# The order in which two weight tensors are loaded and turned, and the banks they are turned in

**Trace summary.** The page is one execution under the profiler, slowest core; times in us unless marked ns, Lnnn a source line. Parts: engine busy times, 40 slices in busy tenths (PEclk is TensorE's granted clock), DMA queues, the critical chain, the costliest instruction groups (busy, mean ns, idle before and its releaser), DMA issues.

```text
span 693.2 us, 10582 instructions
## 1 busy us (share of the span) xinstructions
PE 670.3 (97%) x2757; PEld 494.8 (71%) x2757; DVE 591.0 (85%) x2025; ACT 368.6 (53%) x1088; POOL 422.7 (61%) x396
## 2 busy tenths in 40 slices
PE   3899899999999999999999999999999999999998
PEld 3857676777777777777778777777776777778583
DVE  7669999999999999999992799989999999999300
ACT  2446364675656555756560464666465655656202
POOL 6457987737888787558885488545453545555400
PEclk8899999999999999999999999999999999999899
DMA  8723332002333310013331120002222212000000
GB/s 164 285 49 79 83 82 73 2 1 74 91 79 81 88 43 4 0 50 79 80 88 47 44 69 4 2 17 77 81 79 77 72 39 79 1 0 2 0 1 0
DMA packets 31274, 39.27 MB, mean 57 GB/s; under 512 B 11256, under 2 KB 16525, under 8 KB 30958
## 3 DMA queue, kind: packets, MB, share of 16 engines
q1 hardware_dynamic: 25280, 36.66, 17.9%
q0 software_dynamic: 4352, 1.12, 2.0%
q10 hardware_dynamic: 1582, 0.82, 0.8%
HBM read 10.09 MB, written 0.00 MB: 15 GB/s over the span
## 4 chain that ended last, share of the span: by engine, by line
PE 82%; DVE 12%; DMA 3%; issue 1%; SPq 1%; ACT 0%; DVEq 0%; ACTq 0%
PE y_ps L477 19%; PE y_ps L478 18%; PE y_ps L479 18%; PE acc L459 12%; DVE prod L779 7%; PE z_ps L493 5%; PE g_ps L486 4%; DMA g_sum<-in_L_rec_W 2%; PE y_ps L601 2%; DVE x_tail L753 1%; DVE z L757 1%; SPq L332 1%; DMA rep<-in_tbl 1%; DVE w_tail L717 1%; PE y_ps L542 1%
## 5 line engine op out<-in xcount | busy, mean ns | idle before, releaser
L779 DVE SCALAR_TENSOR_TENSOR prod<-y_ps,x_p,prod 128x128 f32<-128x128 f32 x1600 | 435.4, 341 | 35.7 <-PE y_ps L479 32.3
L930 ACT ACTIVATE prod<-y_ps,x_p 128x128 f32<-128x128 f32 x768 | 219.0, 368 | 245.4 <-PE y_ps L479 242.7
L477 PE MATMUL y_ps<-w_head,x_head 128*128 128x512 f32 (+1 forms) x640 | 301.3, 471 | 6.3 <-DVE prod L779 6.3
L478 PE MATMUL y_ps<-w_tail,x_head 128*128 128x512 f32 (+1 forms) x640 | 249.8, 390 | 0.0
L479 PE MATMUL y_ps<-w_head,x_tail 128*128 128x512 f32 (+1 forms) x640 | 248.8, 389 | 0.0
L388 POOL TENSOR_TENSOR prod<-prod 128x896 f32<-128x896 f32 x64 | 135.9, 2124 | 163.4 <-DVE prod L779 162.9
L378 POOL DMA_INDIRECT emb<-in_tbl,idx x136 | 136.9, 1007 | 50.6 <-issue 30.2
L477 PEld LDWEIGHTS y_ps<-w_head,x_head 128*128 128x128 f32 x640 | 120.4, 188 | 61.7 <-DVE prod L779 25.4
L478 PEld LDWEIGHTS y_ps<-w_tail,x_head 128*128 128x128 f32 x640 | 120.6, 188 | 42.1 <-issue 20.1
L479 PEld LDWEIGHTS y_ps<-w_head,x_tail 128*128 128x128 f32 x640 | 120.2, 188 | 26.1
L459 PE MATMUL acc<-z_ring,w_tiles 128*128 128x512 f32 x192 | 97.8, 593 | 0.0
(11 more groups left out here) (99 smaller groups left out, 324.5 us busy)
## 6 DMA issues: line engine op xcount, KB each, us to landing
rep<-x_sb SPq DMA_DIRECT2D x273, 78.0 KB
g_sum<-in_L_rec_W SPq DMA_DIRECT2D x2, 2496.0 KB, 12.6
rep<-x_sb SPq DMA_DIRECT2D x46, 64.0 KB
emb<-in_tbl,idx POOLq DMA_INDIRECT x136, 2.7
rep<-x_sb SPq DMA_DIRECT2D x90, 22.0 KB
rep<-x_sb SPq DMA_DIRECT2D x15, 58.0 KB
rep<-in_W_top SPq DMA_DIRECT2D x1, 768.0 KB, 4.7
z_ring<-in_L_rec_W SPq DMA_DIRECT2D x1, 760.5 KB, 5.1
```

Of the source, the lines that this page charges most:

```text
L477: pe.matmul(dst, head, wh, start=True, stop=False)
L478: pe.matmul(dst, head, wt, start=False, stop=False)
L779: nc.vector.scalar_tensor_tensor(lane, src, x0_scalar(t, j), lane, ALU.mult, ALU.add).then_inc(dve_done, 1)
L930: nc.scalar.activation(prod[:, t % 2, i], y_ps[(t * BANKS + k) % SLOTS][:, m * H:(m + 1) * H], ACT.Copy, scale=x0_scalar(t, j)).then_inc(a ...
```

**Starting point.**

- time, median of 3 runs: 695.62 us (694.57 to 696.34)
- profiled execution, its own time: 695.06 us
- its span in the trace: 693.2 us
- mean granted TensorE clock: 0.988 of full speed
- TensorE matmul busy: 670.3 us, 97%
- VectorE busy: 591.0 us, 85%
- GpSimd busy: 422.7 us, 61%
- ScalarE busy: 368.6 us, 53%
- chain that ended last, by engine: PE 82%, DVE 12%, DMA 3%

**Computes.**

```python
e = jnp.stack([tbl_0[ids[:, 0]], ..., tbl_38[ids[:, 38]]], axis=1)       # (512, 39, 16)

def _cin_layer(X0, Xi, W, b):
    H = W.shape[0]                                                        # 128
    F0_, Fi = (X0.shape[1], Xi.shape[1])                                  # 39, then 39 or 128
    Wr = W.reshape(H, F0_, Fi)
    return jnp.einsum('hjk,bjd,bkd->bhd', Wr, X0, Xi) + b[None, :, None]

Xi = X0
res = []
for W, b in Ws:                                                           # W0 128x1521, W1 and W2 128x4992
    Xi = _cin_layer(X0, Xi, W, b)
    res.append(Xi.sum(axis=2))
z = jnp.concatenate(res, axis=1)
h = jnp.maximum(jnp.concatenate([z, dense_ctx], axis=1) @ W_top1 + b_top1, 0.0)
h = jnp.maximum(h @ W_top2 + b_top2, 0.0)
y = h @ W_top3
```

**Change tried.** W1 is loaded ahead of W2, and the small constant loads go behind both. The turns go W1 groups 0 to 3, then W1 4, W2 0, W1 5, W2 1 and so on, and the last W2 groups in a row. W2's groups use two other banks, `turn_x0` and `acc0`; the small tables' products use two banks where they had three. The first two of these products stand ahead of W0's turns on TensorE. The turns of the embedding stand behind the wait for all weight copies. The matrices `pick` are made by ScalarE behind W0's copies, where VectorE made them ahead of W0's staging.

```diff
-        turns = ([("hot", a, b_) for a, b_ in hot_turns] + [("w0", a, b_) for a, b_ in w0_turns] + [("w2", a, b_) for a, b_ in w_turns]
-                 + [("w1", a, b_) for a, b_ in w_turns])
-
-        FIRST_LATE = len(turns) - LATE
+        turns = [("hot", a, b_) for a, b_ in hot_turns] + [("w0", a, b_) for a, b_ in w0_turns]
+        FIRST_W = len(turns)
+        LAST_W0 = FIRST_W - 1
+
+        turns += [("w1", a, b_) for a, b_ in w_turns[0:SLOTS]]
+        for i in range(W_TURNS):
+            if SLOTS + i < W_TURNS:
+                turns.append(("w1", *w_turns[SLOTS + i]))
+            turns.append(("w2", *w_turns[i]))
+        turn_banks, users = [], {}
+
+        old_group = []
+        for g, (kind, _, _) in enumerate(turns):
+            others = sum(x[0] == "w2" for x in turns[:g])
+            i = SLOTS + others % 2 if kind == "w2" else (g - others) % SLOTS
+            turn_banks.append((*y_ps, turn_x0, acc0)[i])
+            old_group.append(users[i] if i in users else None)
+            users[i] = g
 
         def turn_bank(g):
-            return (g_ps, z2_ps)[g - FIRST_LATE] if g >= FIRST_LATE else y_ps[g % SLOTS]
+            return turn_banks[g]
...
+            sp.wait_ge(ld_small, 16 * LOADS * len(SMALL))
+            sp.dma_start(w1_raw, w1).then_inc(ld_w1, 16)
+            sp.dma_start(w2_raw, w2).then_inc(ld_w2, 16)
             sp.dma_start(b1_rows[:], b1.unsqueeze(0).to_broadcast([P, H])).then_inc(ld_const, 16)
             sp.dma_start(mask[:], mask_in).then_inc(ld_const, 16)
             for i, b_ in enumerate((b0, b1, b2)):
                 sp.dma_start(bias[:, i:i + 1], b_.rearrange("(p o) -> p o", o=1)).then_inc(ld_const, 16)
-
-            sp.wait_ge(ld_small, 16 * LOADS * len(SMALL))
-            sp.dma_start(w2_raw, w2).then_inc(ld_w2, 16)
-            sp.dma_start(w1_raw, w1).then_inc(ld_w1, 16)
...
-            small_ps = (acc0, g_ps, z2_ps)
+            small_ps = (g_ps, z2_ps)
...
+            pe.wait_ge(ld_small, 16 * LOADS * len(SMALL))
+            for i in range(len(small_ps)):
+                pick_rows(i)
             pe.wait_ge(w0_staged, W0_PIECES + 1)
-            for g in range(HOT_TURNS, HOT_TURNS + W0_TURNS):
+            for g in range(HOT_TURNS, FIRST_W):
                 turn_weights(g)
-
-            pe.wait_ge(w0_tailed, 1)
-
-            pe.wait_ge(ld_small, 16 * LOADS * len(SMALL))
-            ahead = len(small_ps) + 2
-            for i in range(ahead):
+            for i in range(len(small_ps), len(SMALL_GROUPS) - 2):
                 pick_rows(i)
-            pe.wait_ge(ld_w2, 16)
-            first = HOT_TURNS + W0_TURNS
-            for g in range(W_TURNS):
-                turn_weights(first + g)
-                if g % 2 == 1 and ahead < len(SMALL_GROUPS):
-                    pick_rows(ahead)
-                    ahead += 1
             pe.wait_ge(ld_w1, 16)
-            for g in range(first + W_TURNS, FIRST_LATE):
+            for g in range(FIRST_W, len(turns)):
+                kind, a, b_ = turns[g]
+                if (kind, a) == ("w2", 0):
+                    pe.wait_ge(ld_w2, 16)
                 turn_weights(g)
+
+                if g - FIRST_W in (1, 3):
+                    pick_rows(len(SMALL_GROUPS) - 2 + (g - FIRST_W) // 2)
...
+
+            pe.wait_ge(w_copied, len(turns))
+            pe.wait_ge(w_tailed, W_TURNS)
             for q in range(PARTS):
                 turn_emb(0, q)
             pe.wait_ge(x0_first, PARTS)
-
-            pe.wait_ge(w_copied, FIRST_LATE)
-            pe.wait_ge(w_tailed, W_TURNS - LATE)
...
-            dve.wait_ge(ld_ident, 16)
-            for b_, runs in enumerate(REP_RUNS[0:1 + SPREAD]):
-                for row, field, n in runs:
-                    nc.vector.tensor_copy(pick[:, b_, row:row + n], ident[0:ROWS_X0, field:field + n]).then_inc(pick_made, 1)
-
             dve.wait_ge(ld_w0, 16)
...
-            for g in range(FIRST_LATE):
-                if turns[g][0] == "w1" and turns[g - 1][0] == "w2":
+            for g in range(FIRST_W):
+                copy_turned(g)
+            act.wait_ge(ld_ident, 16)
+            for b_, runs in enumerate(REP_RUNS[0:1 + SPREAD]):
+                for row, field, n in runs:
+                    nc.scalar.activation(pick[:, b_, row:row + n], ident[0:ROWS_X0, field:field + n],
+                                         ACT.Copy).then_inc(pick_made, 1)
+            for g in range(FIRST_W, len(turns)):
+                if g == FIRST_W + SLOTS:
                     wrap(0)
                 copy_turned(g)
             copy_first(0)
```

More of the change, by code:

```diff
@@ L88 @@
 SPREAD = 5
-LATE = 0
 HOLD = 4
@@ L415, in turn_weights @@
                 kind, a, b_ = turns[g]
-                if SLOTS <= g < FIRST_LATE:
-                    old = g - SLOTS
+                old = old_group[g]
+                if old is not None:
                     pe.wait_ge(w_copied, old + 1)
-                    wait(pe, w_tailed, sum(x[0] == "w1" for x in turns[:old + 1]))
+                    if turns[old][0] == "w1":
+                        pe.wait_ge(w_tailed, sum(x[0] == "w1" for x in turns[:old + 1]))
+                    if old == LAST_W0:
+                        pe.wait_ge(w0_tailed, 1)
                 rows = turn_rows(kind, a)
@@ L451, in l0_product @@
                 if t == S:
+                    if s == 0:
+                        pe.wait_ge(w0_tailed, 1)
                     pe.wait_ge(z_tailed, s + 1)
@@ L561, in _ @@
                     spread_rows(SLOTS + t)
-            pe.wait_ge(w_copied, len(turns))
-            pe.wait_ge(w_tailed, W_TURNS)
             pe.wait_ge(x0_made, 2)
@@ L682, in _ @@
                 nc.vector.tensor_tensor(dst, diagonal(NF * j + k, n), diagonal(NF * k + j, n), ALU.add).then_inc(w0_staged, 1)
-            dve.wait_ge(w_copied, HOT_TURNS + W0_TURNS)
-            nc.vector.tensor_tensor(w0_stack[STACK:2 * STACK], turn_bank(HOT_TURNS + W0_TURNS - 1)[0:STACK, 0:P],
-                                    w0_stack[0:STACK].bitcast(F32), ALU.subtract).then_inc(w0_tailed, 1)
             def keep_row(i):
@@ L695, in keep_row @@
                     masked[:, i % 3, 0:n * LOD].rearrange("p (f d l) -> p f l d", f=n, l=LO),
-                    (acc0, g_ps, z2_ps)[i % 3][:, 0:n * LOD].rearrange("p (f l d) -> p f l d", f=n, l=LO),
+                    (g_ps, z2_ps)[i % 2][:, 0:n * LOD].rearrange("p (f l d) -> p f l d", f=n, l=LO),
                     lo_mask[:, group_at(i)].unsqueeze(3).to_broadcast(shape), ALU.mult).then_inc(small_masked, 1)
@@ L710, in _ @@
                 sum_rows(i - 1)
+                if i == 3:
+                    dve.wait_ge(w_copied, FIRST_W)
+                    nc.vector.tensor_tensor(w0_stack[STACK:2 * STACK], turn_bank(LAST_W0)[0:STACK, 0:P],
+                                            w0_stack[0:STACK].bitcast(F32), ALU.subtract).then_inc(w0_tailed, 1)
             sum_rows(len(SMALL_GROUPS) - 1)
```

**Estimate beforehand.** The prediction took one chain of waits in the first 40 us, up to the spread products, to bound the change. 695.6 + 3.9 for their later start - 0.5 for earlier loads gave near 699; forecast 699.1 us, between 696.3 and 703.0.

**Effect.** Run time stayed within half a per cent, up by 0.46%.

The changed kernel took 700.08 us (median of 10), the kernel before, on the same chip, 695.70 (median of 10). The ratio of the two, taken over all their runs, is 1.0046, with a 95% interval of 1.0027 to 1.0065: 3.2 us slower, between 1.9 and 4.5.

The account below looks back on a forecast made before the run.

Parts of the forecast that it names:

- Five W1 and ten W2 groups are left when W2 has landed: Behind W2's landing: fifteen groups left for ScalarE to copy, 0.55 us each, 8.3 us in all, from 32.7 to 41.0.
- The last four W2 groups wait for each other's banks: End of the weight copies: these groups alternate between two banks, 0.64 us a group, adding 0.4 us, to 41.4.
- The embedding's turns behind the last copy put 2.36 us there: Ahead of the spread products: turns wait for the last weight copy, then 2.36 us pass; start 43.8 against 39.92.
- The moved constant loads let W1's load begin 0.5 us earlier: Loads at the head: moving the constants brings the small tables and W1's issue forward by an estimated 0.5 us.
- VectorE's shorter work ahead of 30 us ends nothing: Before 30 us: W0's earlier turns and the moved spread matrices shorten VectorE's work, which ended nothing; no term in the sum.
- Nothing behind the spread products has slack: From the spread products on: every microsecond by which they begin later or earlier should reach the end.
- A gap before W2 could let the clock fall and cost 3 us more: TensorE ahead of W2: a longer gap could lower its clock, costing 3 us more; no chance of its own given.

**Why the prediction was right, and which of its terms missed.**

The forecast was 699.1 us, slower by 3.4; measured were 700.08 us and a ratio worth 3.2 us (1.9 to 4.5), and 2.8 us when it was run again.

The main cause of the slower time is that more work stands in a row behind the landing of the second weight: 11.0 us to the first step's spread products, where 7.9 passed before. In an execution of the changed kernel in which TensorE's clock did not fall, the first W2 group was turned at 31.56 us, right behind the landing, and the spread products began at 42.57, 11.0 us later; before, the first W1 group was turned at 32.05 and they began at 39.92, 7.9 us later. Of these 3.1 us, 1.8 are the embedding's turns, which now use banks of W2 and so follow its last copy: 2.45 us from the last copy to the spread products, where 0.61 passed from the last tail (39.31 to 39.92). The other 1.3 are the copies: 8.6 us from that turn to the end of the last copy against 7.3 to the end of the last tail. An experiment bears it out: with the last four W2 groups moved to four free banks, the embedding's turns put under their copies, and TensorE kept busy in two gaps, that stretch fell from 11.0 to 9.0 us, and the ratio to the kernel before from 1.0040 (1.0018 to 1.0062) to 1.0013 (0.9996 to 1.0031), 1.9 us. The clock was 1.00 all along that stretch in both, so there the 2.0 us are those of the banks and the embedding's turns; in the time their share is not told from that of the filled gaps, which alone gave 1.0029 (1.0009 to 1.0049). Without the filled gaps the banks and the embedding's turns gave 1.0039 (1.0013 to 1.0065): the spread products began as early, but in the profile the clock then fell to 0.50 from about 45 to 59 us, and six of its ten executions had both a low mean clock and a long time. What remains with both edits, 0.9 us (0.3 faster to 2.2 slower), agrees with the 1.2 us by which 9.04 exceeds 7.87, within an interval that leaves room for much else.

Point by point:

- *Five W1 and ten W2 groups are left when W2 has landed, and ScalarE copies them at 0.55 each.* The count was right: the order of the list holds the last five W1 groups back, though W1 landed at 24.6. Yet those five cost little: with all ten W1 groups ahead of W2, and the table products ahead of both, the time from W2's landing to the spread products was 10.7 us against 11.1, since VectorE's tails and W2's two banks then held the groups. The price was too high: back to back a copy takes 0.49. The 5.51 us for ten had been paced in part by TensorE's wait for banks of which VectorE still had tails to make: in the kernel before, its turns of the fifth and later W1 groups stood idle 0.20 us first, and 23 of them then took 3.3 us, 0.58 for four where four take 0.44 when nothing holds them. The prediction had 9.35 us from the first turn to the last copy (32.05 to 41.4); at full clock it was 8.6.

```profile
34.22 3.51 PE L422 MATMUL y_ps<-ident,g_sum 128*128 128x128 f32 x23 [0.20 <-DVE w_tail L717]
```

- *The last four W2 groups wait for each other's banks, 0.64 a group, 0.4 us in all.* Measured 1.35 for two groups, where ten of them stood in a row. Moving these four to four free banks saved 0.6 us: from the first W2 copy to the end of the last one, 7.9 us fell to 7.2.
- *The embedding's turns behind the last copy put 2.36 us there.* Measured 2.45. Put under the copies, they left 1.1 us, which ScalarE's and VectorE's copies of the turned embedding need in any case.
- *The moved constant loads let W1's load begin 0.5 us earlier.* This step failed. The first of the two weight loads was issued at 15.54 us before, at 15.27 in the first profile after, and at 15.63 to 16.41 in six further profiles of the new loading order. It waits for the small tables to land, and their landing moves by over a microsecond from one execution to the next; nothing shows that the constants held it.
- *VectorE's shorter work ahead of 30 us ends nothing.* Right. VectorE began the table rows 2.7 us earlier (17.38 against 20.07), but ended them 0.9 later in the first profile (31.28 against 30.37), where the clock was 0.50 from about 26 to 28.5 us, and only 0.6 earlier in the execution at full clock (29.80). With the last two table products moved ahead of W1's groups the rows ended at 29.5 and the ratio stayed at 1.0045, so it was not what set the time.
- *Nothing behind the spread products has slack.* The stretch from there to the end of the span was 653.3 us before and 654.6 after, so the delay went through, but this stretch is not constant: 651.8 to 656.6 in the eight profiles. In both kernels TensorE waits 1.9 us for VectorE a few tens of microseconds later (up to 71.25 us before, 76.28 after). In four profiles of the new order, the first one and the one at full clock from 20 to 74 us among them, the clock fell behind that wait, and there the stretch was 654.6 to 654.9; in the three in which it stayed up, that of the kernel before among them, it was 651.8 to 653.4; in the eighth, 656.6, it fell in the spread products. Whether the change makes this fall more frequent, and so costs time behind the start as well, is not shown.
- *A gap before W2 could let the clock fall and cost 3 us more.* It was given as a danger, not as a term of the sum. In the first profile of the changed kernel it came: 0.50 behind two gaps, 2.4 us on the start of the spread products against an execution without it. Together with the 1.3 us behind that start, this is why that profile is 6.4 us longer than before and the mean only about 3. The Trainium skill says in "TensorE: Matmul & The Clock Gate", section "What's actually happening", that K, the number of clock pulses let through out of eight, is only ever 4 or 8. The trace agrees: but for the microsecond in which it changed, the granted clock was 0.50 or 1.00, and a group took 0.85 or 0.44 us. How often the clock falls, and its mean price, stay open: filling the gaps alone gave 1.0029 (1.0009 to 1.0049), which is not told apart from 1.0040.

So the direction was right for the reasons given, and most of the size. That the sum came out so near is in part luck. It put the start 3.9 us later, where at full clock 3.1 were measured, chiefly because each copy was priced 0.06 us too high; against that stood the 0.5 us of an earlier load, which did not come. And the mean holds what falls of the clock cost, which the sum did not.

**What to carry to other kernels.**

When two loads are swapped so that the one with more work behind it lands first, count what is left behind the second landing: here the order of the list, not the landing, held five groups of W1 back, and 16 us of transfer still ended at the same place. Count too what else holds them: with all ten ahead of W2 only 0.4 us were won, because the tails and the two banks then set the pace. A bank or buffer lent to a new user moves the work of its next user as well, and that wait (the embedding's turns behind W2's last copy) put 1.8 us more on the path, the largest single item here. And a mean time per instruction taken from a stretch that was paced by another engine is an upper bound: 0.55 became 0.49 once the pacing was gone.

**What the runs showed of the hardware.**

- One and the same kernel began its spread products at 44.96 us in one execution and at 42.57 in another. In the first the granted clock was 0.50 in parts of 25 to 36 us, in the second 1.00 from 20 to 74 us; the gap before the fifth W1 group was 2.36 us in both.
- A clock of 0.50 came without a gap as well: with the embedding's turns under the copies it held from 46 to 58 us in the middle of 128x512 products, which had begun at 42.33 behind 11 us of turns, with no idle time over 0.46 us since 31.36.
- The clock also rose while TensorE did nothing but turn 128x128 blocks: in that same run the groups went from 0.85 to 0.44 us near 35.4, in a stretch of nothing but turns that had begun at 31.36. The Trainium skill says in "TensorE: Matmul & The Clock Gate", Part 4: PE-mode transpose, that full rate does not engage for that mode. Here the trace differs, for fp32 turns that the kernel makes with `pe.transpose` and the trace lists as MATMUL with the identity, and the measurement decides.
